# Head-weight products on VectorE in place of TensorE, and a written-out order with 86 idle transposes, in a four-layer graph kernel

## The chip, the cores and the metric

The kernel runs on the 8 cores of one Trainium2 chip, the same program on each, with 4 of the 32 graphs on every core and no exchange between cores. The metric is the device time in microseconds (us) of the slowest core. The kernel before has a median of 268.31 us over 3 runs (267.85 to 269.31).

## What is computed

For each of 32 graphs of 256 nodes with 256 features (`x`), four layers stand one behind another, each on the rectified layer norm of the running `x`, with its result added to `x`. All use one 256x256 adjacency. The parts that matter here:

```
h = relu(layernorm(x))                          # ahead of each of the four layers
# layer 0, one attention head: Wh = h W, logits e_src + e_dst, softmax, attn Wh
# layer 1, four heads (W_heads [4,256,256], a_heads [4,512]), then one output head:
Wh = einsum('bnf,hfo->bhno', h, W_heads)
f1 = einsum('bhno,ho->bhn', Wh, a[:, :O])       # source part of the logits
f2 = einsum('bhno,ho->bhn', Wh, a[:, O:])       # target part of the logits
e = leaky(f1[..., None] + f2[..., None, :]), masked by adj, softmax, then attn Wh, elu
# output head on the 4*256 features, elu, ffn, layernorm with gain and bias
# layer 2: messages summed over neighbours; layer 3: 8-head attention with Wq, Wk, Wv, Wo
```

The kernel forms `f1` and `f2` as `h (W_h a_h)`: it multiplies each head's 256x256 weight by its two attention vectors once, in the setup, which gives 8 columns of 256 numbers. These products are what the change moves.

## The kernel before, in words

**Slots.** A core's four graphs are slots 0 to 3. Each slot has two PSUM banks of 128x512 words, `bankA` and `bankB`, and buffers of its own in SBUF. A slot's work is a graph of some 150 named steps (`pass_steps`), each on one engine: `P` TensorE, `D` VectorE, `A` ScalarE, `G` GpSimd, `S` the queue of SyncE. I write a step as slot, name and number: 0.proj:5 is slot 0's sixth projection, 3.mix:5 is slot 3's sixth product of attention and values, w.spread:0 is a setup step.

**The setup.** Steps of slot `w` prepare the weights: split them into a high and a low part for the fp32r products (split0, split1, split5, lo1, lo5), transpose Wq, Wk, Wv, W2, Wo (wturn, whi, wlo), spread vectors over the partitions with four transposes of a broadcast column (spread), and form the products of weights with attention vectors. They use the two PSUM banks of slot 3 in turn (`SET_BANK`, `BANK_USES`: step n waits until the readers of step n-2 are done), so slot 3's first transposes (3.turn:0) wait for the last setup step on VectorE (bias, L1110 and L1111) and on ScalarE (gbet).

**The products in question.** For layer 0 (dots0) and for the output head (dots5) VectorE multiplies a weight tile with a spread vector and sums along the row in one instruction (`dots`, L1025), two tiles by two vectors. For the four heads TensorE does it: wt (L1376) transposes a head's weight, 4 transposes; wcopy (L862) copies them from PSUM to the tile `junk` on ScalarE; wdot (L1387) multiplies them with two columns of `acol`; wa (L1066) copies the result on VectorE; cols1 (L1071 to L1073) rounds all 8 columns for sdp. These tables name the setup's steps in their order on each engine:

```
    "P": [("aturn", 0), ("spread", 0), ("aturn", 2)] + [x for n in range(H1) for x in (("wt", n), ("wdot", n))] +
         [("wturn", 0), ("spread", 5)] +
         [("wturn", n) for n in range(2, 8)] + [("aturn", 1), ("bvo", 0), ("brows", 0), ("brows", 1)],
```

**The order.** `interleave` lays all steps out on five engines with a table of durations (`STEPS`, `SET_TIMES`, `ARRIVE`): at each moment it takes the step with the highest rank, where rank is the longest chain behind the step plus tabled offsets (`URGENT`, `FAVOUR`, `SET_FAVOUR`). The result is one list; `walk` goes through it once for each engine and emits that engine's steps. So each engine runs its steps strictly in this order, and a step that waits on a semaphore holds all that stand behind it on its engine. `WARM` puts a number of idle transposes (keep_busy, L1667, into a bank that nobody uses then) ahead of a TensorE step; there are 93.

**Steps that the text names.** stats, coef, norm, turn, hi, lo: layer norm, transposes of the normed rows, and their high and low parts. proj: products with W. sdp, sd, dst, edge, leak, logit, prob: logits and softmax numerators of an attention. pturn, pvals, mix: transposes of the numerators, their copy, product with the values. expo, elu, ehi, elast: the ELU and its two parts. eturn, eT, up, relu, down, ysum, x1: the feed-forward part. msg, mlo, self, nbr, x2: layer 2. q, k, v, qlo, klo, put, score, smax, sprob, spturn, spvals or spcopy, smix, oturn, wo, done: layer 3; put is the queue's rearrangement of the q and k parts, six DMAs each.

Of the kernel before, what the change touches and what calls it, by code (L numbers as in the profile page):

```python
# [329 lines left out]
def all_steps():  # L330
# [14 lines left out]
    for n in range(H1):  # L345
        need(SETUP, ("wcopy", n), ("wt", n))
        need(SETUP, ("wdot", n), ("wcopy", n), ("acols", 2))
        need(SETUP, ("wa", n), ("wdot", n))
# [1349 lines left out]
```

## Time and profile before

| | |
|---|---|
| median of 3 runs | 268.31 us (267.85 to 269.31) |
| the profiled execution's own time | 269.29 us |
| its span, first to last instruction, slowest core (core 1) | 267.5 us |
| spans of the 8 cores | 265.1 to 267.5 us |
| TensorE busy | 245.6 us, 92% of the span, x1762 |
| VectorE busy | 202.9 us, 76%, x678 |
| ScalarE busy | 182.0 us, 68%, x476 |
| GpSimd busy | 85.2 us, 32%, x152 |
| mean granted clock of TensorE | 1.000 on every core |
| the chain that ended last | PE 46%, DVE 21%, ACT 10%, issue 7%, POOL 5%, DVEq 5% |

PE is TensorE, DVE VectorE, ACT ScalarE, POOL GpSimd, SP SyncE. A row of the timeline gives the start in the span, the duration, the engine, the source line and the operation, output tile before `<-` and inputs behind it, with buffer numbers left out; in square brackets stands how long the engine was idle before it and what it waited for. Equal neighbours are merged with a count (x4). A matmul in fp32 is two passes, so a mix of four matmuls is x8 in the trace. A row of the windows gives start and end of a stretch, its length, and the busy time of each engine in it, with the granted clock of TensorE, the share of the DMA engines and GB/s behind. TensorE's idle transposes count as busy.

### The profile page before, as it was taken

To read this page: it belongs to the slowest core of one execution; us is meant where nothing else is said; L and a number is where in the kernel's file an instruction comes from. 1 tells how busy PE (TensorE), PEld (TensorE's weight loads), DVE (VectorE), ACT (ScalarE), POOL (GpSimd) and SP (SyncE) were. 2 spreads that over 40 slices of the span, in tenths; PEclk is the share of its full clock that TensorE was granted. 3 is DMA by queue.
4 is the path that set the end of the run, shared out by engine and by line. 5 is a ranking of instruction groups with operands and counts; after the bars stand their busy time and mean duration, and the time that the engine had idled before them with its cause. 6 is when DMAs were issued, how large, how long until landed. Compare 5 with 4: busy or idle time off the path is not lost.

```text
span 267.5 us, 5351 instructions; the slowest of 8 cores (265.1 to 267.5 us)
## 1 busy us (share of the span) xinstructions
PE 245.6 (92%) x1762; PEld 212.1 (79%) x1762; DVE 202.9 (76%) x678; ACT 182.0 (68%) x476; POOL 85.2 (32%) x152
## 2 busy tenths in 40 slices
...
DMA packets 10770, 13.48 MB, mean 50 GB/s; under 512 B 1233, under 2 KB 7414, under 8 KB 10742
## 3 DMA queue, kind: packets, MB, share of 16 engines
...
## 4 chain that ended last, share of the span: by engine, by line
PE 46%; DVE 21%; ACT 10%; issue 7%; POOL 5%; DVEq 5%; POOLq 2%; DMA 2%; ACTq 0%
PE bankA L1425 9%; PE bankB L1425 7%; PE bankB L1513 6%; DVE LG L1169 3%; PE bankA L1634 3%; PE bankB L1616 3%; DVE LG L1177 3%; PE bankA L1526 3%; DMA HN<-in_L_gnn_a_out 2%; PE bankA L1529 2%; PE bankB L1526 2%; ACT HN L902 2%; PE bankB L1667 2%; POOLq L791 2%; DVE EL L1025 2%
## 5 line engine op out<-in xcount | busy, mean ns | idle before, releaser
L823 POOL TENSOR_TENSOR STACKS<-EL,STACKS 128x256 fp32r<-128x256 f32 x24 | 18.9, 807 | 62.4 <-ACT STACKS L980 62.4
L933 ACT ACTIVATE PLAIN<-LG,NMX 128x256 f32<-128x256 f32 x48 | 23.9, 502 | 5.5 <-DVE NMX L1177 5.3
L902 ACT ACTIVATE HN<-PLAIN,NMR,RS 128x256 f32<-128x256 f32 x32 | 17.5, 595 | 8.4 <-POOL NMR L792 8.2
L1177 DVE CUSTOM_DVE_ANT_0 LG<-LG,LK 128x256 f32<-128x256 f32 x48 | 21.7, 492 | 1.8 <-ACT LK L925 1.3
L959 ACT ACTIVATE PT<-bankB 128x512 f32<-128x512 f32 x32 | 18.9, 590 | 2.3 <-PE bankB L1513 2.3
L1513 PE MATMUL bankB<-ident,PR 128*128 128x128 f32 x128 | 19.0, 277 | 1.4 <-DVE SMX L1314 0.8
L790 POOL TENSOR_TENSOR RS<-VE,minus_half 128x2 f32<-128x2 f32 x20 | 14.7, 736 | 14.0 <-DVE NM L1131 11.4
L925 ACT ACTIVATE LK<-LG 128x512 f32<-128x512 f32 x24 | 15.1, 628 | 3.8 <-DVE LG L1169 3.5
L1513 PEld LDWEIGHTS bankB<-ident,PR 128*128 128x128 f32 x128 | 14.1, 140 | 4.0 <-issue 2.5
L1529 PE MATMUL bankA<-UNDER,PT 128*128 128x256 f32 x64 | 15.6, 387 | 1.4 <-ACT PT L959 1.4
L947 ACT ACTIVATE PR<-LG,SMX 128x256 f32<-128x256 f32 x32 | 15.9, 501 | 1.0 <-DVE SMX L1314 0.5
L1124 DVE BATCH_NORM_STATS2 ST<-PLAIN 128x6 f32<-128x256 f32 x32 | 12.0, 417 | 5.5 <-DMA PLAIN<-in_x 4.7
L1526 PE MATMUL bankB<-PT,UNDER 128*128 128x256 f32 x64 | 15.4, 384 | 0.7 <-ACT PT L959 0.7
L947 ACT ACTIVATE PR<-LK,SMX 128x256 f32<-128x256 f32 x32 | 16.0, 506 | 0.0
L1169 DVE SCALAR_TENSOR_TENSOR LG<-bankA,SD,mask 128x256 f32<-128x256 f32 x32 | 13.8, 476 | 2.5 <-PE bankA L1497 2.3
L1526 PE MATMUL bankA<-PT,UNDER 128*128 128x256 f32 x64 | 15.3, 382 | 0.0
L980 ACT ACTIVATE STACKS<-EL 128x512 fp32r<-128x512 f32 x16 | 10.0, 628 | 7.5 <-DVE EL L1226 7.3
L1616 PE MATMUL bankB<-STACKS 96*128 96x256 f32 x64 | 14.4, 319 | 0.7 <-ACT PT L959 0.3
L1529 PEld LDWEIGHTS bankA<-UNDER,PT 128*128 128x128 f32 x64 | 11.7, 190 | 3.6 <-ACT PT L959 2.1
L1526 PEld LDWEIGHTS bankB<-PT,UNDER 128*128 128x128 f32 x64 | 11.7, 190 | 2.7 <-ACT PT L959 1.2
L1314 DVE CUSTOM_DVE_ANT_0 LK<-bankB,mask 128x256 f32<-128x256 f32 x32 | 12.1, 420 | 2.3 <-PE bankB L1616 2.1
L1425 PE MATMUL bankA<-w5h,STACKS 128*128 128x258 f32 x64 | 12.7, 291 | 0.8 <-DVE STACKS L1240 0.8
...
## 6 DMA issues: line engine op xcount, KB each, us to landing
...
```

The costliest lines, as they stand in the source:

```text
L823: ins = pool.tensor_tensor(EQ[s][:, c * H1 + e, :], EL[s][:, c, :], ER[s][:, e * K + c, :].bitcast(f32), ALU.subtract)
L902: ins = act.activation(HN[s][:, t, :], src[s][:, t, :], f, bias=NMR[s][:, t:t + 1], scale=RS[s][:, t:t + 1])
L933: ins = act.activation(PR[s][:, t, :], LG[s][:, t, :], ACT.Exp, bias=NMX[s][:, t:t + 1], scale=-1.0, accum_out=SUM[g % 2][s][:, t:t + 1])
L947: ins = act.activation(PR3[s][:, o, :], SG[h % 2][s][:, o, :], ACT.Exp, bias=SMX[h % 2][s][:, o:o + 1], scale=-1.0, accum_out=SUM3[s][:, t ...
L959: act.activation(side[s][:, :, :], two(bank), ACT.Copy).then_inc(pvals_up[s], 1)
L1169: ins = dve.scalar_tensor_tensor(LG[s][:, t, :], dst_bank(s, g)[:, 0:N], SD[s][:, t, h:h + 1], mask[:, t, :], ALU.add, ALU.add)
L1177: ins = dve.tensor_tensor_reduce(out=LG[s][:, t, :], in0=LG[s][:, t, :], in1=LK[s][:, t, :], scale=-SLOPE[g], scalar=3.0e38, op0=ALU.add, ...
L1425: last = pe.matmul(bank, stat(a, k), mov(b, k), start=(n == 0), stop=(n == len(ops) - 1))
L1513: last = pe.transpose(bank[:, j * N + t * P:j * N + (t + 1) * P], (PR if r < GATS else PR3)[s][:, t, j * P:(j + 1) * P], ident[:, :])
L1526: last = pe.matmul(gm_bank(s, g)[:, t * N:(t + 1) * N], VAL[s][:, j, c:c + P], PT[s][:, j, :], start=(j == 0), stop=(j == T - 1))
L1529: last = pe.matmul(bankA[s][:, t * D:(t + 1) * D], PT[s][:, j, t * P:(t + 1) * P], VAL[s][:, j, 0:D], start=(j == 0), stop=(j == T - 1))
L1616: last = pe.matmul(bankB[s][:, o * N:(o + 1) * N], QS[s][0:STACK, place_of(head), t * P:(t + 1) * P], KS[s][0:STACK, place_of(head), :], s ...
```

## The change

The four heads' products go to VectorE: the steps wt, wcopy, wdot, wa and cols1 are gone; spread:1 to spread:4 (four transposes each on TensorE) spread the two vectors of a head into a bank of slot 3, and dots1 (VectorE) multiplies the head's weight with them there, four instructions a head; dots1:3 also does cols1's rounding. The bank's next user waits for dots1: spread:3 for dots1:0, spread:4 for dots1:1, wturn:0 for dots1:2, spread:5 for dots1:3. The planner with its ranks is gone: `PLAN` lists each engine's steps, all 841 of them, and `interleave` only merges the lists. The order differs from the planner's in every stage. `WARM` has 86 idle transposes at other places.

```diff
-    "P": [("aturn", 0), ("spread", 0), ("aturn", 2)] + [x for n in range(H1) for x in (("wt", n), ("wdot", n))] +
+    "P": [("aturn", 0), ("spread", 0), ("aturn", 2)] + [("spread", 1 + h) for h in range(H1)] +
...
+PLAN = {
+    "P": """
+        w.aturn:0 w.spread:0 0.turn:0 w.aturn:2 0.proj:0 1.turn:0 w.spread:1 0.dst:0 1.proj:0 w.spread:2
...
-              ] + [x for n in range(H1) for x in ((("wt", n), [("wcopy", n)]), (("wdot", n), [("wa", n)]))] +
+              ] + [(("spread", 1 + h), [("dots1", h)]) for h in range(H1)] +
...
-WARM = {(SETUP, "spread", 0): 1, (SETUP, "aturn", 2): 6, (0, "turn", 0): 3, (0, "proj", 0): 15, (2, "dst", 0): 3,
-        (1, "mix", 0): 6, (3, "mix", 3): 6, (3, "eturn", 4): 15, (0, "turn", 4): 4, (3, "up", 0): 4,
-        (2, "msg", 0): 2, (2, "q", 0): 7, (0, "spturn", 1): 5, (3, "turn", 4): 2, (2, "score", 1): 2,
-        (0, "spturn", 3): 4, (2, "spturn", 0): 1, (3, "spturn", 2): 4, (2, "spturn", 5): 1, (1, "spturn", 7): 2}
+WARM = {(SETUP, "aturn", 0): 11, (0, "turn", 0): 13, (0, "proj", 0): 15, (1, "turn", 0): 2,
+        (1, "proj", 0): 1, (SETUP, "spread", 2): 9, (0, "mix", 0): 2, (2, "dst", 5): 3, (0, "turn", 4): 20,
+        (3, "up", 0): 1, (2, "msg", 0): 3, (1, "turn", 4): 1, (3, "turn", 4): 1, (0, "score", 3): 1,
+        (2, "score", 3): 1, (3, "spturn", 0): 1, (3, "smix", 0): 1}
...
-                def wa(_, n):
-
-                    dve.wait_ge(set_pe, nth("wdot", n))
-                    cols = SET_BANK["wdot", n][:, 0:2 * K].rearrange("p (k j) -> p k j", j=2)
-                    dst = WA1[:, :, :].rearrange("p k (j h) -> p k j h", h=H1)[:, :, :, n]
-                    dve.tensor_copy(dst, cols).then_inc(set_dve, 1)
-
-                def cols1(*_):
-
-                    dve.drain()
+                def dots1(_, h):
+
+                    dve.wait_ge(w1_in[h], 16)
+                    dve.wait_ge(set_pe, nth("spread", 1 + h))
+                    rows = two(SET_BANK["spread", 1 + h])
+                    dots([(WA1[:, t, j * H1 + h:j * H1 + h + 1], raw1[:, h, t, :], rows[:, j, :])
+                          for t in range(K) for j in range(2)])
+                    if h < H1 - 1:
+                        dve.sem_inc(set_dve, 1)
+                        return
                     dve.tensor_copy(a1w[:, :, 0, :], WA1[:, :, :])
```

In steps, three stretches of TensorE's order that the prediction speaks of, before and now:

```
before: 3.mix:4 2.eturn:4 1.down:0 2.up:0 0.turn:3 3.proj:5 0.msg:0 3.dst:5 1.turn:3 2.down:0 1.msg:0 3.pturn:5 0.nbr:0 3.mix:5 1.nbr:0 3.eturn:4
now:    3.mix:4 1.down:0 0.msg:0 2.eturn:4 3.proj:5 2.up:0 3.dst:5 0.nbr:0 1.turn:3 2.down:0 3.pturn:5 1.msg:0 3.mix:5 0.turn:4 3.eturn:4
before: 0.turn:4 3.up:0 0.q:0 3.down:0 2.turn:3 0.k:0 0.v:0 1.turn:4 2.msg:0 1.q:0 1.k:0 2.nbr:0 0.score:0 3.turn:3 1.v:0 3.msg:0
now:    3.up:0 1.nbr:0 3.down:0 0.q:0 2.turn:3 0.k:0 2.msg:0 0.v:0 1.turn:4 2.nbr:0 1.q:0 3.turn:3 0.score:0 1.k:0 0.score:1 2.turn:4 3.msg:0
before: 3.msg:0 2.turn:4 0.score:1 2.q:0 3.nbr:0 0.spturn:0
now:    3.msg:0 2.q:0 2.k:0 3.nbr:0 0.spturn:0
```

And of VectorE's, ahead of slot 3's start:

```
before: 0.stats:1 wa:2 1.rinv:0 1.x0:0 2.rinv:0 1.stats:1 wa:3 cols1 0.lo:1 dots5:0
now:    0.stats:1 1.rinv:0 dots1:2 dots1:3 2.sd:0 0.lo:1 2.edge:0 1.x0:0 2.logit:0 1.stats:1 dots5:0
before: 0.logit:3 bob 1.pnorm:1 1.edge:2 0.pnorm:3 0.edge:4 bias 0.elu:1
now:    1.pnorm:1 1.edge:2 0.elu:0 0.logit:3 1.logit:2 bob bias 0.pnorm:3 1.edge:3 1.elu:0 0.edge:4
```

TensorE at the head of the program, as its instructions stand (L1361 and L1373 are aturn, L1351 and L1363 spread:0, L1436 and L1426 0.turn:0, L1667 and L1657 the idle transposes), before:

```order
L1361 MATMUL bankA3<-ident,LG3 128x4
L1667 MATMUL bankB2<-ident 128x128
L1351 MATMUL bankB3<-ident,acol 128x128 x4
L1667 MATMUL bankB2<-ident 128x128 x6
L1361 MATMUL bankA3<-ident,HN3 128x20
L1667 MATMUL bankB2<-ident 128x128 x3
L1436 MATMUL bankA0<-ident,HN0 128x128 x4
L1667 MATMUL bankB0<-ident 128x128 x15
```

and now:

```order
L1657 MATMUL bankB2<-ident 128x128 x11
L1373 MATMUL bankA3<-ident,LG3 128x4
L1363 MATMUL bankB3<-ident,acol 128x128 x4
L1657 MATMUL bankB2<-ident 128x128 x13
L1426 MATMUL bankA0<-ident,HN0 128x128 x4
L1373 MATMUL bankA3<-ident,HN3 128x20
L1657 MATMUL bankB0<-ident 128x128 x15
```

Eleven idle transposes now stand ahead of everything, and slot 0's transposes ahead of the second aturn, whose input comes by DMA.

VectorE behind slot 0's second layer norm statistics (L1124 and L1136; L1193 and L1205 are 1.rinv:0, L1204 1.x0:0, L1066 wa:2, L1038 dots1:2), before:

```order
L1124 BN_STATS ST0<-PLAIN0 128x6 x2
L1127 BN_AGGR MV0<-ST0 128x2 x2
L1066 COPY WA1<-bankA3 128x4
L1193 RECIPROCAL RI0_1<-SUM0_1 128x2
L1196 TENSOR_TENSOR RI0_1<-RI0_1,linked 128x2
L1204 SCALAR_TENSOR_TENSOR PLAIN1<-bankA1,RI0_1,PLAIN1 128x256 x2
```

and now:

```order
L1136 BN_STATS ST0<-PLAIN0 128x6 x2
L1139 BN_AGGR MV0<-ST0 128x2 x2
L1205 RECIPROCAL RI0_1<-SUM0_1 128x2
L1208 TENSOR_TENSOR RI0_1<-RI0_1,linked 128x2
L1038 ISA junk,WA1<-UNDER0,bankB3 128x256
L1038 ISA WA1 128x1
```

Where one small copy stood, the first of dots1:2's four instructions now stands (each is the multiply-and-sum and the read of its sum), and slot 1's x0 comes after dots1:2 and dots1:3.

TensorE around slot 3's last ELU (L1529 and L1519 are 3.mix:5, L1538 and L1528 3.eturn:4, L1436 and L1426 0.turn:4, L1548 and L1538 3.up:0), before, behind 1.nbr:0:

```order
L1667 MATMUL bankB1<-ident 128x128 x15
L1538 MATMUL bankB3<-ident,EL3 128x128 x4
L1667 MATMUL bankA3<-ident 128x128 x4
L1436 MATMUL bankB0<-ident,HN0 128x128 x4
L1667 MATMUL bankA0<-ident 128x128 x4
L1548 MATMUL bankA3<-UNDER3,wup 128x256 x4
```

and now:

```order
L1519 MATMUL bankA3<-UNDER3,PT3 128x256 x4
L1657 MATMUL bankB3<-ident 128x128 x20
L1426 MATMUL bankB0<-ident,HN0 128x128 x4
L1528 MATMUL bankB3<-ident,EL3 128x128 x4
L1657 MATMUL bankA3<-ident 128x128
L1538 MATMUL bankA3<-UNDER3,wup 128x256 x4
```

0.turn:4 has moved ahead of 3.eturn:4, and 20 idle transposes stand between it and 3.mix:5.

## Rows read from the trace of the kernel before

**Rows 1.** Windows of the span: bounds, length, busy time (count) of each engine

```profile
10.00:35.37 25.37, 23.06 (x167) 21.46 (x166) 18.77 (x70) 19.55 (x47) 11.30 (x18) 1.00 0.57 162
35.37:68.16 32.79, 30.95 (x174) 25.03 (x172) 29.38 (x101) 25.11 (x58) 8.22 (x10) 1.00 0.00 1
...
88.30:156.97 68.67, 65.39 (x407) 57.99 (x405) 51.04 (x156) 47.98 (x117) 28.98 (x44) 1.00 0.00 1
156.97:199.99 43.02, 40.47 (x269) 35.99 (x270) 29.28 (x81) 20.71 (x46) 24.78 (x52) 1.00 0.17 38
...
207.65:264.90 57.25, 55.20 (x579) 45.18 (x577) 46.68 (x173) 44.93 (x152) 2.65 (x6) 1.00 0.34 78
```

**Rows 2.** Timeline, VectorE's last bias instruction and TensorE's 3.turn:0

```profile
67.74 0.42 DVE L1111 TENSOR_SCALAR ffnb<-bankB 128x256 f32<-128x256 f32 x1
...
68.30 0.63 PE L1436 MATMUL bankA<-ident,HN 128*128 128x128 f32 x4
```

**Rows 3.** Timeline, 165 to 206 us, steps of slot 3's chain and the waits

```profile
165.61 0.38 PE L1497 MATMUL bankA<-ident,SD 128*128 128x128 f32 x2
...
169.79 0.19 ACT L933 ACTIVATION_READ_ACCUMULATOR PLAIN<-LG,NMX 128x1 f32 x1
...
171.12 0.60 PE L1513 MATMUL bankB<-ident,PLAIN 128*128 128x128 f32 x4
...
172.52 1.99 PE L1529 MATMUL bankA<-UNDER,PT 128*128 128x256 f32 x8
...
175.30 1.80 PE L1667 MATMUL bankB<-ident 128*128 128x128 f32 x15
177.47 0.66 PE L1538 MATMUL bankB<-ident,EL 128*128 128x128 f32 x4 [0.37 <-DVE EL L1233]
...
181.82 0.84 ACT L986 ACTIVATE PT<-bankA,bcol 128x256 f32<-128x256 f32 x2 [1.89 <-PE bankA L1548]
...
183.62 0.59 PE L1557 MATMUL bankB<-wdown,PT 128*128 128x256 f32 x2
...
186.31 0.68 DVE L1253 TENSOR_TENSOR LK<-bankB,EL 128x512 f32<-128x512 f32 x1
...
202.88 0.60 PE L1436 MATMUL bankB<-ident,HN 128*128 128x128 f32 x4
...
203.57 0.93 PE L1667 MATMUL bankA<-ident 128*128 128x128 f32 x7
205.18 0.39 PE L1425 MATMUL bankA<-HH,wqh 128*128 128x256 f32 x1 [0.68 <-DVE HL L1144]
```

**Rows 4.** Groups by line, busy us, mean ns: wt, wdot and wa

```profile
L1376 PE MATMUL bankB<-ident,UNDER 128*128 128x128 f32 x16 | 2.4, 275 | 0.0
...
L1387 PE MATMUL bankA<-acol,junk 128*128 128x2 f32 x32 | 3.9, 243 | 0.9 <-ACT junk L862 0.9
...
L1066 DVE COPY WA<-bankA 128x4 f32<-128x4 f32 x4 | 0.6, 149 | 1.1 <-PE bankA L1387 1.0
```

**Rows 5.** Timeline, VectorE's dots0 and 0.edge:0 and dots5, with GpSimd's subtractions

```profile
5.60 0.42 DVE L1025 CUSTOM_DVE_ANT_0 junk<-UNDER,bankB 128x256 f32<-128x256 f32 x1 [0.67 <-DMA UNDER<-in_L_gnn_W]
...
6.97 0.08 DVE L1025 DVE_READ_ACCUMULATOR2_ANT WA<- 128x1 f32 x1
...
16.66 1.27 POOL L774 TENSOR_TENSOR w1l<-UNDER,w1h 128x512 fp32r<-128x512 f32 x1 [2.02 <-ACT w1h L877]
...
17.55 0.88 DVE L1169 SCALAR_TENSOR_TENSOR LG<-bankA,SD,mask 128x256 f32<-128x256 f32 x2
...
35.81 4.03 POOL L780 TENSOR_TENSOR w5l<-UNDER,w5h 128x512 fp32r<-128x512 f32 x3 [0.54 <-ACT w5h L894]
...
37.39 1.40 DVE L1025 CUSTOM_DVE_ANT_0 EL<-UNDER,EL 128x256 f32<-128x256 f32 x1
```

**Rows 6.** Timeline, TensorE's idle transposes ahead of 0.proj:0

```profile
9.70 3.24 PE L1667 MATMUL bankB<-ident 128*128 128x128 f32 x15
```

**Rows 7.** Timeline of SyncE's queue, the six DMAs of a put, 212 to 216 us

```profile
212.14 4.02 SPq L748 DMA_DIRECT2D STACKS<-PARTS  x6
```

More of the change, by code:

```diff
@@ L344, in all_steps @@
     need(SETUP, ("dots5", 0), ("arows5", 0))
[L345 to L348, printed above, removed]
+    for h in range(H1):
+        need(SETUP, ("spread", 1 + h), ("acols", 2))
+        need(SETUP, ("dots1", h), ("spread", 1 + h))
     need(SETUP, ("acols", 0), ("aturn", 0))
@@ L431, in share, with planned @@
     return SHARED.get(step[0], 0)
+def planned(word):
+    s, step = word.split(".")
+    name, arg = step.split(":")
+    return SETUP if s == "w" else int(s), (name, int(arg))
 def interleave(after):
-    follow = {x: [] for x in after}
-    for x in after:
-        for b in after[x]:
-            follow[b].append(x)
-    chain = {}
-    for x in reversed(list(after)):
-        chain[x] = max([delay(x[1], y[1]) + chain[y] for y in follow[x]], default=times(x[1])[0])
+    left = {e: [planned(word) for word in words.split()][::-1] for e, words in PLAN.items()}
@@ L457, in interleave @@
-    for x in after:
-        if not missing[x]:
-            enable(x)
-    for _ in after:
-        start, e = min((max(free[e], min(able[e].values())), e) for e in "PDAGS" if able[e])
-        x = max((y for y in able[e] if able[e][y] <= start), key=rank)
-        start = max(able[e][x], free[e] - beside(last[e], x))
-        del able[e][x]
-        last[e] = x
-        busy = times(x[1])[0]
-        late[x] = share(x[1]) * max(0, min(loud - start, busy / (1 - share(x[1]))))
-        if x[1][0] in LOUD or busy > 2000 and e == "G":
-            loud = start + busy
-        free[e] = start + busy + late[x] + ISSUE[e]
-        began[x] = start
-        order.append((start, len(order), x))
-        for y in follow[x]:
-            missing[y] -= 1
-            if not missing[y]:
-                enable(y)
@@ L477, in interleave @@
-    return [x for _, _, x in sorted(order)]
-WARM = {(SETUP, "spread", 0): 1, (SETUP, "aturn", 2): 6, (0, "turn", 0): 3, (0, "proj", 0): 15, (2, "dst", 0): 3,
-        (1, "mix", 0): 6, (3, "mix", 3): 6, (3, "eturn", 4): 15, (0, "turn", 4): 4, (3, "up", 0): 4,
-        (2, "msg", 0): 2, (2, "q", 0): 7, (0, "spturn", 1): 5, (3, "turn", 4): 2, (2, "score", 1): 2,
-        (0, "spturn", 3): 4, (2, "spturn", 0): 1, (3, "spturn", 2): 4, (2, "spturn", 5): 1, (1, "spturn", 7): 2}
+    while any(left.values()):
+        able = []
+        for e in "PDAGS":
+            if left[e] and all(b in began for b in after[left[e][-1]]):
+                x = left[e][-1]
+                ready = max([began[b] + delay(b[1], x[1]) for b in after[x]] + [arrives(x)])
+                able.append((max(ready, free[e] - beside(last[e], x)), e))
+        start, e = min(able)
+        x = left[e].pop()
+        last[e], began[x], free[e] = x, start, start + times(x[1])[0] + ISSUE[e]
+        order.append((start, len(order), x))
```

187 lines of the change are left out of this document (98 added, 89 removed), and 3 rows, old and new, of the table URGENT.

## The prediction

> **What bounds the kernel now.** I read the windows of the span first, cut at the places where one thing hands over to the next [rows 1]. From 10 to 68.16 us VectorE is the fullest but for TensorE: idle 25.37 - 18.77 = 6.6 us before 35.37 and 32.79 - 29.38 = 3.4 us after it, while TensorE is idle 2.3 and 1.8. From 88.30 on TensorE is the engine: idle 3.3 of 68.7 us, then 2.6 of 43.0, then 2.1 of 57.3, with its idle transposes counted as busy. The granted clock is 1.00, the 2.4 GHz level, in every window, so the clock changes no term below.
>
> Next, where slot 3 enters. Its first transposes start at 68.30, right behind the last bias row of VectorE, which runs 67.74 to 68.16 [rows 2]: slot 3's PSUM banks serve the setup until then. So what sets VectorE's pace before 68 sets slot 3's start. Then slot 3's own chain at the end of the GAT stage [rows 3]: its steps are ready well before TensorE takes them. 3.dst:5 starts at 165.61 behind 0.msg:0; the softmax numerators of 3.prob:5 are done at 169.98, their transposes start at 171.12; 3.relu:0 is done at 182.66, 3.down:0 starts at 183.62; that ends about 185.5, and VectorE adds it at 186.31. 3.msg:0 stands at the bound 199.99 of [rows 1].
>
> **The change part by part.**
>
> *The products.* TensorE loses 16 transposes (2.4 us) and 32 narrow passes (3.9 us) [rows 4]; it gains four times four transposes of the same size, 2.4 us. Net 3.9 us less work, in a stretch where it waits anyway, and ScalarE loses four copies where it has room. VectorE loses four copies, 0.6 us [rows 4], and gains four heads of four multiply-and-sum instructions. The row nearest to these is dots0:0, the same instruction with the same operands, one in SBUF and one in PSUM: from 5.60 to 7.05, 1.45 us a head [rows 5]. The upper bound is dots5:0: two of its four took 1.40 in place of 0.42 us beside GpSimd's subtractions of w5 (35.81 to 39.84) [rows 5], which makes 1.45 + 2 x 0.98 = 3.4 us a head. I take 1.45, as the edge step, the nearer row with its one operand from PSUM, took 0.44 us a pass beside GpSimd's w1 subtraction [rows 5], and it has as many elements as the pass of 0.42. So +5.8 - 0.6 = +5.2 us (bound 13.0) of VectorE work; the a1w rounding that ended cols1 stays.
>
> The Trainium skill (SBUF — State Buffer, section Who interferes with whom) has a rule for this: a VectorE instruction with at most one SBUF input does not contend with GpSimd, one with two SBUF inputs does. By it the sum has 5.2 us, against 13.0 if the long dots5 row were the pattern; the rows of this case agree with it, as dots5 has both operands in SBUF and the edge step has not.
>
> *VectorE's balance up to the bias.* The order puts two steps of about 0.9 us (0.pnorm:3, 0.edge:4) behind the bias and one (1.logit:2) ahead of it: about 0.9 us less. So 5.2 - 0.9 = +4.3 us of work against 10.0 us of idle time. Two of the new steps stand where VectorE waited for slot 0's round trip, the other two behind 0.stats:1, so I take 5.0 of the 6.6 idle us before 35.37 as filled and 0.8 of the 3.4 behind: 4.3 - 5.8 = **-1.5 us** at 68.30. Bounds: +4.3 (no wait filled) and -5.7 (every wait filled). What is late there: slot 2, as 2.sd:0 stands behind dots1:3 and its rounding; and 2.dst:0, wturn:2 and 0.proj:1 are queued on TensorE behind spread:5, whose bank is free only when dots1:3 has read it. Slot 2 has time: it is slot 3 that closes each stage.
>
> *Idle transposes.* Ahead of 0.proj:0 there are 39 in place of 25, at 3.24/15 = 0.216 us there [rows 6]. TensorE has nothing else to do there than wait for slot 0's norm, so I cost them at nothing; if that cover is short, 15 x 0.216 = 3.2 us at most, on slot 0 alone. Elsewhere 0.12 us each [rows 3]; after 88 us there are 33 in place of 59, fewer by 3 us, in waits that stay or go with what they wait for, so nothing by themselves.
>
> *From 0.proj:5 to 3.proj:5.* 0.msg:0 goes ahead of 3.proj:5 and 2.up:0 behind it. 3.msg:0, the same form, ran from 199.99 to 202.88 [rows 1, 3], 2.9 us; 2.up:0 has eight passes like 3.mix:5, 1.9 us [rows 3]. So **+1.0 us**. The 3.3 idle us before it I leave as they are.
>
> *From 3.proj:5 to 3.msg:0,* slot 3's chain. 3.dst:5 waits behind 2.up:0 in place of 0.msg:0: -1.0. 3.pturn:5 goes ahead of 1.msg:0: 171.12 - 169.98 = -1.1. 3.mix:5 goes behind 1.msg:0: it stood 1.4 us behind its transposes, now 0.4 + 2.9 = 3.3: +1.9. 3.eturn:4 keeps its place in time: before, 15 transposes and a wait filled the 2.9 us that expo and ELU took; now 20 transposes (2.4) and 0.turn:4 do [rows 3]. 3.down:0 goes ahead of 0.q:0: 183.62 - 182.66 = -0.9. 3.ysum:0 no longer stands behind 0.qlo:0, as 0.q is later: 186.31 - 185.5 = -0.8. Sum **-1.9 us**; bounds 0 (each wait finds another cause) and -3.8 (1.msg costs nothing).
>
> *From 3.msg:0 to 0.spturn:0.* Before, TensorE waited for slot 2's low part: 203.57 + 0.93 with idle transposes, then 0.68 idle, 1.6 us in all [rows 3]. Now 2.turn:4 stands ahead of 3.msg:0, so 2.q:0 finds its input; but 1.v:0 (half of a msg, 1.45) goes behind and 0.score:1 and 2.turn:4 (0.7) ahead: -1.6 + 0.7 = **-0.9 us**, bounds +0.7 and -1.6.
>
> *SyncE.* 2.put:0 goes ahead of 1.put:1. A put is six DMAs, 4.0 us of issue [rows 7], so 1.put:1 lands that much later; 1.spcopy:1 waits for it, behind slot 3's k steps on VectorE. I cost it at nothing; without that cover it is 4 us on slot 1, with three others to work on.
>
> *The rest,* 57.25 us of attention from 207.65 to 264.90 [rows 1], has the same work; I change nothing.
>
> Sum: -1.5 + 1.0 - 1.9 - 0.9 = -3.3 us. The profiled execution has 267.5 us of span and 1.8 around it, 269.29 in all, 1.0 above the median of the runs, 268.31. Off the median: **265.0 us**.
>
> **The rivals.**
>
> *VectorE cannot take it (slower).* If dots1 does not fall into waits, the bias comes 4.3 us later and slot 3 with it. For it: between 35.37 and 68.16 VectorE is 90% busy, and dots1:2 and dots1:3 in a row hold 0.lo:1, 2.sd:0 and 2.edge:0 for 3 us. Against it: 6.6 us of idle time where the steps stand. Time: 265.0 + 5.8 = 270.8. The sum changes sign where VectorE fills under 2.5 of the 10.0 idle us. The Trainium skill (Perfetto Trace Analysis, section Optimizing Scalar/DVE Operations) says that when VectorE is saturated it may make sense to move work from it to ScalarE; by that rule this change, which goes the other way, ends here, and the 90% row agrees with it while the 74% of the window before does not.
>
> *Nothing moves.* The early gain is lost as TensorE reaches 3.turn:0 no sooner (the order puts 1.mix:1 ahead of it), and slot 3's steps find VectorE or GpSimd busy where TensorE kept them waiting. Then -1.5 and -1.9 drop out: 265.0 + 3.4 = 268.4. For it: 3.mix:5 was made later.
>
> *More goes.* The new order also halves TensorE's other idle time from 88.30 to 199.99, 3.3 + 2.6 us [rows 1]: 265.0 - 2.9 = 262.1. For it: 26 fewer idle transposes there. Against: no row shows what the other waits would meet.
>
> **How the numbers follow.** Forecast 45% (263 to 267 by itself), more 15%, nothing 18%, slower 22%. A measurement of this kernel can tell about 0.5%, 1.3 us. Faster by more: 0.60; within: 0.18; slower: 0.22. The range 261.0 to 269.8 takes in the forecast, the larger gain and no change, and leaves out most of the slower case and the far end of the larger one.
>
> **What would show it.** Right: dots1 at 1.4 to 1.6 us a head; bias end near 66.6; 3.pturn:5 within 0.3 us of 3.prob:5; no idle before 2.q:0; 0.spturn:0 near 204.3. Wrong: the bias past 69, VectorE idle under 3 us from 10 us to the bias and yet slot 3 late; or 3.turn:0 waiting on TensorE's own queue; or 0.spturn:0 early and the attention longer than 58 us.

## The result and the profile after

The changed kernel takes 264.62 us (median of 4 runs, 264.15 to 265.28), the one before 268.61 us on the same chip (267.85 to 269.31): a ratio of 0.9856, 95% interval 0.9829 to 0.9883. The profiled execution took 264.15 us, its slowest core 262.4 us. So 4.0 us went, where 3.3 were forecast. The number holds; of the six stretches that the forecast put a term on or left at nothing, only one came out as it said, and that one by another step than the forecast named. Executions in a slower state, in which the cores of one die show a lower granted clock, are left out of every median and ratio in this text.

The page of the changed kernel first (busy time of each engine, then the span in 40 slices), and two cores of the list of cores:

```profile
PE 242.0 (92%) x1723; PEld 208.3 (79%) x1723; DVE 211.0 (80%) x706; ACT 179.1 (68%) x472; POOL 83.6 (32%) x152
...
PEclk9999999979999999999999999999999999999999
```

```profile
core 0: 261.2 us, clock 0.993
...
core 6: 262.4 us, clock 0.993
```

The clock was granted in full on every core before; now each shows a mean of 0.99, and the one 7 in the row of slices (52.5 to 59 us) is where core 6 fell to the lower level of 1.2 GHz (from 52.0 us on). VectorE, which took the products over, is busy 80% of the span.

Next the windows of core 6, the slowest, cut at the events of [rows 1] (start of dots5:0, end of the bias, 0.proj:5, 3.proj:5, 3.msg:0, 0.spturn:0, last wo), with 3.turn:0 added; the columns are those of [rows 1]:

```profile
10.00:34.40 24.40, 20.74 (x141) 17.60 (x139) 22.26 (x89) 16.41 (x38) 8.04 (x12) 1.00 0.52 165
34.40:66.74 32.34, 29.59 (x156) 24.15 (x156) 28.75 (x109) 23.93 (x59) 10.73 (x16) 0.95 0.00 1
69.67:87.36 17.69, 16.82 (x103) 14.20 (x101) 15.63 (x57) 15.14 (x40) 2.83 (x4) 1.00 0.01 1
87.36:154.40 67.04, 65.17 (x405) 57.98 (x404) 54.29 (x157) 47.09 (x116) 26.93 (x45) 1.00 0.00 1
154.40:198.06 43.66, 39.04 (x262) 34.78 (x261) 31.12 (x86) 21.16 (x47) 30.63 (x60) 1.00 0.17 37
198.06:204.68 6.62, 6.62 (x47) 6.08 (x46) 5.25 (x15) 3.07 (x9) 0.00 (x0) 1.00 0.49 103
204.68:259.75 55.07, 52.98 (x563) 43.43 (x561) 45.78 (x171) 45.50 (x153) 2.65 (x6) 1.00 0.38 86
```

The lengths beside those of before [rows 1, 2], slowest core against slowest core:

| stretch | before | after | difference | forecast |
|---|---|---|---|---|
| start to 3.turn:0 | 68.30 | 69.67 | +1.4 | -1.5 |
| to 0.proj:5 | 20.00 | 17.69 | -2.3 | 0 |
| to 3.proj:5 | 68.67 | 67.04 | -1.6 | +1.0 |
| to 3.msg:0 | 43.02 | 43.66 | +0.6 | -1.9 |
| to 0.spturn:0 | 7.66 | 6.62 | -1.0 | -0.9 |
| to the end of the last wo | 57.25 | 55.07 | -2.2 | 0 |
| sum | 264.90 | 259.75 | -5.1 | -3.3 |

The first two belong together: the new order puts 1.mix:1 and 1.dst:3, 1.89 and 0.38 us of TensorE, ahead of 3.turn:0. Behind 3.turn:0 these lengths agree to 0.2 us on all eight cores of either kernel; up to it they differ, 65.9 to 68.3 us before and 67.7 to 69.7 now. In the kernel before the difference comes from the head: 0.proj:0 starts at 10.34 to 12.70 us, and from there to 3.turn:0 every core takes 55.6 us. In the changed kernel 0.proj:0 starts at 10.8 on every core, and from there it takes 56.9 to 58.9. So on the slowest core the head gave 1.9 us, and the stretch behind it cost 3.3. (The profiled execution of before stands 0.7 us above its median, that of after 0.5 below, hence 5.1 here and 4.0 between the medians.)

**The products.** One head of dots1, then dots1:3 with its rounding, and what GpSimd, TensorE and ScalarE do beside it (timeline of the changed kernel):

```profile
24.83 0.42 DVE L1038 CUSTOM_DVE_ANT_0 junk<-UNDER,bankB 128x256 f32<-128x256 f32 x1
...
26.20 0.08 DVE L1038 DVE_READ_ACCUMULATOR2_ANT WA<- 128x1 f32 x1
26.22 3.72 POOL L794 TENSOR_TENSOR w1l<-UNDER,w1h 128x512 fp32r<-128x512 f32 x3
...
27.54 0.41 DVE L1038 CUSTOM_DVE_ANT_0 EL<-UNDER,bankA 128x256 f32<-128x256 f32 x1
...
28.04 0.72 DVE L1084 CAST a1w<-WA 128x16 fp32r<-128x16 f32 x1
28.83 1.15 DVE L1086 TENSOR_TENSOR a1w<-WA,a1w 128x16 fp32r<-128x16 f32 x1
30.03 0.65 PE L1363 MATMUL bankA<-ident,acol 128*128 128x128 f32 x4 [1.92 <-DVE a1w L1086]
```

From 24.83 to 26.28 is 1.45 us a head, and dots1:3 takes no more beside GpSimd's subtractions (26.22 to 29.94). But the two tiny instructions behind it, of 16 columns, end only with GpSimd's row, and TensorE stands 1.92 us at spread:5, whose bank they hold.

**The head.** The idle transposes ahead of 0.proj:0 and its first pass, against [rows 6]:

```profile
8.66 1.86 PE L1657 MATMUL bankB<-ident 128*128 128x128 f32 x15
10.78 0.39 PE L1415 MATMUL bankA<-w0h,HH 128*128 128x258 f32 x1 [0.26 <-DVE HL L1156]
```

They end at 10.52, and 0.proj:0 starts 0.05 us behind its input, which 0.lo:0 has ready at 10.73. The same 15 transposes took 3.24 us before and take 1.86 now.

**Slot 3's entry.** Bias, brows:1, gbet and 3.turn:0 in the same timeline:

```profile
66.33 0.41 DVE L1123 TENSOR_SCALAR ffnb<-bankB 128x256 f32<-128x256 f32 x1
67.28 0.60 PE L1363 MATMUL bankA<-ident,bcol 128*128 128x128 f32 x4
67.72 1.89 PE L1516 MATMUL bankB<-PT,UNDER 128*128 128x256 f32 x8
...
68.51 0.59 ACT L880 ACTIVATE gbet<-bankA 128x512 f32<-128x512 f32 x1
69.45 0.38 PE L1487 MATMUL bankA<-ident,SD 128*128 128x128 f32 x2
69.67 0.60 PE L1426 MATMUL bankA<-ident,HN 128*128 128x128 f32 x4
```

The bias ends at 66.74, as forecast (66.6). 3.turn:0 does not follow it: gbet, which also has to free its bank, ends at 69.10, since brows:1 now stands behind 1.mix:1, and 0.mix:2 and 0.dst:4 are queued ahead as well.

**Slot 3's chain** behind 3.proj:5 (154.40), to set against [rows 3]:

```profile
162.76 0.38 PE L1487 MATMUL bankA<-ident,SD 128*128 128x128 f32 x2
...
165.50 1.99 PE L1547 MATMUL bankB<-wdown,PT 128*128 128x256 f32 x8 [0.94 <-ACT PT L999]
...
166.71 0.20 ACT L946 ACTIVATION_READ_ACCUMULATOR PLAIN<-LG,NMX 128x1 f32 x1
...
167.33 0.60 PE L1503 MATMUL bankB<-ident,PLAIN 128*128 128x128 f32 x4
...
170.56 1.89 PE L1519 MATMUL bankA<-UNDER,PT 128*128 128x256 f32 x8
...
179.49 1.99 PE L1547 MATMUL bankB<-wdown,PT 128*128 128x256 f32 x8
...
181.59 0.69 DVE L1265 TENSOR_TENSOR LK<-bankB,EL 128x512 f32<-128x512 f32 x1 [0.21 <-PE bankB L1547]
```

3.pturn:5 starts 0.42 us behind the last numerators (2.down:0 is in its way), 3.down:0 0.05 behind the relu, and ysum is the row at 181.59. From 3.proj:5 to ysum it was 186.31 - 156.97 = 29.34 us, and is 181.59 - 154.40 = 27.19. Then the chain loses it again:

```profile
189.49 0.25 DVE L1139 BATCH_NORM_AGGREGATE MV<-ST 128x2 f32<-128x6 f32 x2
...
189.76 1.41 POOL L827 TENSOR_TENSOR EL<-PLAIN,bob 128x256 f32<-128x256 f32 x2
...
191.13 0.19 POOL L807 TENSOR_TENSOR NM<-zero,MV 128x2 f32<-128x2 f32 x1
...
192.80 1.09 ACT L915 ACTIVATE HN<-PLAIN,NMR,RS 128x256 f32<-128x256 f32 x2 [0.52 <-POOL NMR L812]
...
194.57 0.60 PE L1426 MATMUL bankA<-ident,HN 128*128 128x128 f32 x4
...
196.93 0.68 DVE L1156 TENSOR_TENSOR HL<-bankA,HH 128x512 fp32r<-128x512 f32 x1
```

Slot 3's statistics are ready at 189.74, but GpSimd is still at 1.coef:4 (its bob rows) and starts 3.coef:3 at 191.13; 3.turn:3 (194.57) then waits behind 1.q:0, and 3.lo:3 (196.93) on VectorE. From ysum to 3.msg:0 it takes 16.47 us where it took 13.68 [rows 1, 3].

### The profile page after: what moved, and what is told of

Its sections match the earlier page's. It is cut to its first block, busy times and chain, and to the rows that moved or that the text cites. A ratio compares the mean times of both kernels' runs of the same rounds, so it can differ in the third digit from the quotient of the medians.

```text
span 262.4 us, 5298 instructions; the slowest of 8 cores (261.2 to 262.4 us)
## 1 busy us (share of the span) xinstructions
PE 242.0 (92%) x1723; PEld 208.3 (79%) x1723; DVE 211.0 (80%) x706; ACT 179.1 (68%) x472; POOL 83.6 (32%) x152
## 4 chain that ended last, share of the span: by engine, by line
PE 48%; DVE 18%; issue 11%; POOL 9%; ACT 6%; POOLq 4%; DVEq 4%; ACTq 0%
PE bankA L1415 8%; PE bankB L1503 7%; PE bankB L1415 6%; PE bankA L1516 3%; PE bankA L1624 3%; PE bankB L1606 3%; PE bankA L1519 3%; DVE LG L1189 3%; POOLq L811 2%; DVE EL L1038 2%; PE bankB L1516 2%; POOL EL L827 2%; ACT PLAIN L946 2%; POOL EL L835 2%; DVE LG L1181 2%
## 5 line engine op out<-in xcount | busy, mean ns | idle before, releaser
L843 POOL TENSOR_TENSOR STACKS<-EL,STACKS 128x256 fp32r<-128x256 f32 x24 | 17.9, 766 | 59.1 <-ACT STACKS L993 59.1
L1189 DVE CUSTOM_DVE_ANT_0 LG<-LG,LK 128x256 f32<-128x256 f32 x48 | 20.8, 474 | 1.7 <-ACT LK L938 1.0
L807 POOL TENSOR_TENSOR NM<-zero,MV 128x2 f32<-128x2 f32 x16 | 3.3, 208 | 40.0 <-DVE MV L1139 40.0
L1136 DVE BATCH_NORM_STATS2 ST<-PLAIN 128x6 f32<-128x256 f32 x32 | 12.0, 417 | 4.8 <-DMA PLAIN<-in_x 3.9
L1519 PE MATMUL bankA<-UNDER,PT 128*128 128x256 f32 x64 | 15.5, 385 | 0.3 <-ACT PT L972 0.2
L1657 PE MATMUL bankB<-ident 128*128 128x128 f32 x77 | 12.3, 313 | 1.6 <-POOL ident L787 1.6
L1519 PEld LDWEIGHTS bankA<-UNDER,PT 128*128 128x128 f32 x64 | 11.7, 190 | 2.3 <-ACT PT L972 0.8
L1516 PEld LDWEIGHTS bankA<-PT,UNDER 128*128 128x128 f32 x64 | 11.8, 190 | 2.2 <-ACT PT L972 0.8
```

Source lines behind the costliest of these rows:

```text
L843: ins = pool.tensor_tensor(EQ[s][:, c * H1 + e, :], EL[s][:, c, :], ER[s][:, e * K + c, :].bitcast(f32), ALU.subtract)
L1189: ins = dve.tensor_tensor_reduce(out=LG[s][:, t, :], in0=LG[s][:, t, :], in1=LK[s][:, t, :], scale=-SLOPE[g], scalar=3.0e38, op0=ALU.add, ...
L1516: last = pe.matmul(gm_bank(s, g)[:, t * N:(t + 1) * N], VAL[s][:, j, c:c + P], PT[s][:, j, :], start=(j == 0), stop=(j == T - 1))
L1519: last = pe.matmul(bankA[s][:, t * D:(t + 1) * D], PT[s][:, j, t * P:(t + 1) * P], VAL[s][:, j, 0:D], start=(j == 0), stop=(j == T - 1))
```

## The experiments

Each ratio is against the kernel before on the same chip. Not all runs were on one chip, so two of them are best compared by their ratios; between medians of different chips half a microsecond says little. PLAN rows are given as steps that change places.

**1 and 2. The two halves of the change, one at a time.** old_products keeps the new order and puts the products back on TensorE; old_order keeps the old order and moves the products to VectorE.

```diff
  old_products
-   1.turn:0 spread:1 0.dst:0 1.proj:0 spread:2 spread:3 1.dst:0
+   1.turn:0 wt:0 0.dst:0 wdot:0 1.proj:0 wt:1 1.dst:0 wdot:1
...
-   1.rinv:0 dots1:2 dots1:3 2.sd:0
+   1.rinv:0 wa:2 wa:3 cols1:0 2.sd:0
  old_order
-   wt:0 wdot:0 0.dst:0 wt:1 2.turn:0 1.proj:0 wdot:1
+   spread:1 0.dst:0 spread:2 2.turn:0 1.proj:0
...
-   1.stats:1 wa:3 cols1:0
+   1.stats:1 dots1:3
```

> The changed kernel's written-out order and its 86 idle transposes, with the products of the kernel before put back (wt and wdot on TensorE, wcopy on ScalarE, wa and cols1 on VectorE; the nine idle transposes ahead of spread:2 stand ahead of wdot:1). Theory of the order: the gain of 3.7 to 4 us comes from the order of the later stages, so this kernel keeps it: 264 to 265.5 us. Rival, the work taken off TensorE: TensorE is the engine that is full from start to end, and it has 3.9 us more work here, so this stands near the kernel before: 267.5 to 269 us.

> The order of the kernel before, step by step, and its 93 idle transposes, with the products on VectorE: each wt becomes its spread, each wa its dots1, wdot, wcopy and cols1 go. Theory of the order: the products alone give nothing, or cost up to 4.3 us where VectorE cannot take them: 268 to 272 us. Rival, the work taken off TensorE: most of the gain is here: 264.5 to 266 us.

old_products: 268.25 us, ratio 0.998 (0.9962 to 0.9999). old_order: 272.30 us, ratio 1.012 (1.0095 to 1.0144). Neither half, as put here, gives the gain. The stretches tell them apart better than the totals. From 3.turn:0 to 0.proj:5 and on to 3.proj:5, old_products takes 17.69 and 67.04 us, the changed kernel's figures, and old_order 20.00 and 68.71, those of before. So these stretches go by the order alone. When they begin goes by order and products together: 3.turn:0 is at 73.56 in old_products and 71.45 in old_order, 69.67 in the changed kernel and 68.30 before. In old_order dots1:3 stands late on VectorE, and spread:5 waits for its bank:

```profile
36.18 0.17 DVE L1086 CAST a1w<-WA 128x16 fp32r<-128x16 f32 x1
36.43 0.18 DVE L1088 TENSOR_TENSOR a1w<-WA,a1w 128x16 fp32r<-128x16 f32 x1
36.66 1.08 PE L1365 MATMUL bankA<-ident,acol 128*128 128x128 f32 x4 [2.62 <-DVE a1w L1088]
```

(These two instructions take 0.17 and 0.18 us where none of GpSimd's subtractions runs beside them.) Every core of old_order also falls to the lower clock once at 34 to 38 us, about where this wait is, and three fall once before it, at 19 to 21 us; how much of the 3.4 us is the wait's and how much the clock's was not tried apart. In old_products VectorE stands 6.35 us at wa:3, which asked for a fairer trial:

```profile
32.84 0.17 DVE L1141 COPY WA<-bankA 128x4 f32<-128x4 f32 x1 [6.35 <-PE bankA L1462]
```

**3. old_products_b.** The products on TensorE again, where they wait less.

```diff
-   0.mix:0 2.proj:0 wdot:2 1.pturn:0 wt:3 1.mix:0 wdot:3 wturn:0
+   0.mix:0 wdot:2 2.proj:0 wt:3 1.pturn:0 wdot:3 1.mix:0 wturn:0
...
-   1.rinv:0 wa:2 wa:3 cols1:0 2.sd:0 0.lo:1
+   1.rinv:0 wa:2 2.sd:0 0.lo:1 wa:3 cols1:0
```

> As old_products, with the products put where they wait less: wdot:2, wt:3 and wdot:3 earlier on TensorE (wdot:3 ahead of 1.mix:0), wa:3 and cols1 behind 0.lo:1 on VectorE, the nine idle transposes left out. In old_products VectorE stood 6.35 us at wa:3 for wdot:3, and that kernel reached 3.turn:0 3.9 us after the changed one; behind 3.turn:0 all stages but the attention took as long as in the changed kernel. Theory, that the products on TensorE cost their own time (3.9 us of work and the round trip over ScalarE) wherever they stand: 266.5 to 268 us. Rival, that only the place of wa:3 cost it, and the products may stay on TensorE in this order: 264 to 265.5 us.

267.54 us, ratio 0.9946 (0.9919 to 0.9972): as the theory had it. 3.turn:0 is at 71.69, 2.0 us behind the changed kernel, and the next two stretches are again 17.68 and 67.07. So the new order by itself gives 0.5%, and with the ratio 0.9856 of the changed kernel the move of the products is worth 0.9%, 2.4 us, in it; in the old order it costs 1.2%, 3.4 us. (Part of old_products' lateness was the clock: its two cores without a fall reach 3.turn:0 at 70.1, as the two of old_products_b do, at 70.0 and 70.3.)

**4. round_apart.** The rounding as a step of its own, out of GpSimd's way.

```diff
-                    if h < H1 - 1:
-                        dve.sem_inc(set_dve, 1)
-                        return
+                    dve.sem_inc(set_dve, 1)
+
+                def cols1(*_):
+
+                    dve.drain()
                     dve.tensor_copy(a1w[:, :, 0, :], WA1[:, :, :])
...
-   2.sd:0 0.lo:1 2.edge:0 1.x0:0
+   2.sd:0 0.lo:1 2.edge:0 cols1:0 1.x0:0
```

> The changed kernel with the rounding of dots1:3 (cast and subtraction of a1w) as a step of its own behind 2.edge:0. In the changed kernel these two take 0.72 and 1.15 us beside GpSimd's subtractions of w1, hold spread:5's bank, and TensorE waits 1.9 us ahead of spread:5, after which its granted clock is at 1.2 GHz for some 3 us. Theory, that this wait is on the path: cast and subtraction back to 0.45 us together, no clock fall before 56 us, the bias at 64.5 to 65.5, time 262.5 to 263.5 us. Rival, that VectorE is the bound there and the same work just comes later, or that the stages behind absorb it: 264 to 265 us.

263.31 us, ratio 0.9788 (0.9761 to 0.9814): faster than both kernels, and its interval lies below that of the changed one. Its timeline:

```profile
26.27 3.75 POOL L797 TENSOR_TENSOR w1l<-UNDER,w1h 128x512 fp32r<-128x512 f32 x3
...
30.39 0.18 DVE L1089 CAST a1w<-WA 128x16 fp32r<-128x16 f32 x1
30.64 0.17 DVE L1091 TENSOR_TENSOR a1w<-WA,a1w 128x16 fp32r<-128x16 f32 x1
```

spread:5 starts at 28.10 in place of 30.03, without the wait of 1.92 us. The expected clock did not come: five cores still show falls between 41 and 56 us. So it is the wait that was on the path.

**5. no_idle.** All 86 idle transposes left out (`WARM = {}`).

> The changed kernel without any of its 86 idle transposes. Theory, that they stand in waits and keep TensorE's granted clock at its upper level: without them the clock is at 1.2 GHz in the head of the program and again behind 0.turn:4, and the time is 266 to 269 us. Rival, that they only fill or even lengthen waits: 263.5 to 265 us.

268.67 us, ratio 0.999 (0.9966 to 1.0014): without them the whole gain is gone. In the head 1.proj:0 starts at 15.69 in place of 14.88, although 0.proj:0 starts earlier. Behind 3.mix:5, where the changed kernel has 20 of them, the windows of no_idle show the lower level on its slowest core; core 5, below it, kept the upper level from 3.proj:5 to 3.msg:0:

```profile
174.00:182.00 8.00, 5.25 (x15) 4.14 (x16) 4.50 (x10) 2.07 (x6) 6.36 (x11) 0.63 0.00 1
...
154.71:198.39 43.68, 36.35 (x238) 32.10 (x236) 31.11 (x86) 21.13 (x47) 30.62 (x60) 1.00 0.17 37
```

On the slowest core 3.up:0 takes 3.78 us, 1.99 in the changed kernel, and 3.proj:5 to 3.msg:0 is 46.23 us in place of 43.66. Core 5 has no idle transposes there either and takes 43.68, the changed kernel's figure. So these 2.6 us are the clock's, and the 20 transposes are worth them by keeping it up.

**6. before_few_idle.** The kernel before without the 28 idle transposes behind its 3.msg:0.

```diff
-        (2, "msg", 0): 2, (2, "q", 0): 7, (0, "spturn", 1): 5, (3, "turn", 4): 2, (2, "score", 1): 2,
-        (0, "spturn", 3): 4, (2, "spturn", 0): 1, (3, "spturn", 2): 4, (2, "spturn", 5): 1, (1, "spturn", 7): 2}
+        (2, "msg", 0): 2}
```

> The kernel before without the 28 idle transposes that it has behind 3.msg:0 (7 at 2.q:0, 21 in the attention), nothing else changed. Behind 0.spturn:0 the changed kernel took 55.1 us where the one before took 57.25, with 5 idle transposes in place of 21. Theory, that these take TensorE's time (1.8 us in the attention): 1.2 to 2 us faster than before, the attention 55.4 to 56 us. Rival, that they stand in waits, and it is the order that shortens the attention: within 0.5 us of the kernel before, the attention still 57 us.

268.93 us, ratio 0.9981 (0.9959 to 1.0002), the attention 57.26 us, of which TensorE is idle 4.1 us in place of 2.1. The rival holds: these stood in waits, and the change's smaller number of them is not what shortened the attention.

**7 and 8. after_idle and apart_idle.** Idle transposes in the waits that come before the fall of the clock, in the changed kernel and in round_apart.

```diff
+        (SETUP, "spread", 5): 13, (1, "proj", 1): 8, (SETUP, "wturn", 4): 10,
...
+        (1, "proj", 1): 8, (SETUP, "wturn", 4): 10,
```

> The changed kernel with idle transposes in the three waits of TensorE ahead of its clock fall: 13 at spread:5, 8 at 1.proj:1, 10 at wturn:4 (1.9, 1.1 and 1.4 us of waiting). Theory, that the waits let the granted clock fall to 1.2 GHz for about 3 us, between 31 and 41 or 50 and 55 us, and that this is on the path: clock 1.00 on every core, 3.turn:0 some 1.3 us earlier, 263 to 263.6 us. Rival, that VectorE sets the pace there and the clock costs nothing: 264.3 to 265 us.

> round_apart (263.31 us) with 8 idle transposes at 1.proj:1 and 10 at wturn:4. In round_apart five or six cores still show the clock at 1.2 GHz for 3 us behind the wait at wturn:4 or 1.proj:1; the cores that do not reach 3.turn:0 1.4 us earlier. Theory: clock 1.00 on every core, 262 to 262.8 us. Rival, that the transposes themselves hold up what stands behind them: 263.3 us or more.

after_idle: 263.99 us, ratio 0.9799 (0.9769 to 0.9829). apart_idle: 263.97 us, ratio 0.9806 (0.977 to 0.9841). The clock does what was expected; here the window of the changed kernel behind its wait at wturn:4, then the same steps in after_idle:

```profile
50.73:56.08 5.35, 5.35 (x29) 4.66 (x29) 3.83 (x15) 2.33 (x6) 0.00 (x0) 0.68 0.00 0
```

```profile
50.72:56.00 5.28, 4.94 (x33) 4.33 (x34) 4.99 (x18) 3.66 (x10) 0.00 (x0) 1.00 0.00 0
```

The time follows little. after_idle's interval just touches that of the changed kernel: 0.6% between the ratios, 0.6 us between the medians, 0.2 between the slowest cores (262.2 us). apart_idle gains nothing on round_apart, though 3.turn:0 comes at 67.0 to 67.3 on every core of its profiled execution.

What a fall costs depends on where it comes, and the cores of one execution show it. In round_apart, the cores without a fall reach 3.turn:0 at 67.3 us (one, whose head was late, at 68.0), those with a fall at 41 to 43 us at 67.3 to 67.5, and those with one at 51 us at 68.8; these are the slowest. In the changed kernel it is 68.3 to 68.4 us with a fall at 42 to 43, 69.67 on core 6, the slowest, with one at 52.0, and 69.04 on core 5, with one at 31.2 and one at 51.7. So the late fall goes with 1.3 to 1.4 us on the core that sets the time, and the one ten microseconds earlier with nothing. Core 0 of the changed kernel has a fall at 30.4 us, behind the wait at spread:5, and 3.turn:0 at 67.79, earlier than the 68.2 to 68.7 of after_idle, which has none there. Whether the added transposes hold up the steps behind them was not tried apart.

**9 and 10. attn_old and attn_new.** The order of the last stage, swapped between the kernels from the start of 0.spturn:0 on.

```diff
  attn_old
-   0.spturn:0 1.v:0 1.score:0 0.score:2 2.v:0 1.score:1
+   1.v:0 0.spturn:0 0.score:2 2.v:0 1.score:0 0.spturn:1
  attn_new
-   0.spturn:0 2.k:0 0.score:2 2.v:0 1.score:0 0.spturn:1
+   2.k:0 0.spturn:0 1.score:0 0.score:2 2.v:0 1.score:1
```

> The changed kernel up to where 0.spturn:0 starts in its trace; from there every engine's steps, and SyncE's puts, stand in the order of the kernel before, without idle transposes. Theory, that the order of the attention is what shortened it (55.07 for 57.25 us from 0.spturn:0 to the last wo): 266.3 to 267 us, the stretch 57 us again. Rival, that the work which is already done when it begins decides: 264.5 to 265.3 us, the stretch 55 to 55.6 us.

> The counterpart: the kernel before up to where 0.spturn:0 starts in its trace, products on TensorE, and from there the order of the changed kernel, without idle transposes. Theory, that the order of the attention is what shortened it: 266.3 to 267.3 us, the stretch from 0.spturn:0 some 55.2 us. Rival: 268.3 to 269 us.

attn_old: 266.77 us, ratio 0.9906 (0.9884 to 0.9928). As 1.v:0 changes sides of 0.spturn:0, I compare from 3.msg:0 to the end of the last wo: the windows of before, after and attn_old.

```profile
199.99:264.90 64.91, 62.18 (x622) 51.34 (x622) 51.15 (x188) 48.85 (x163) 4.93 (x10) 1.00 0.38 87
```

```profile
198.06:259.75 61.69, 59.60 (x608) 49.51 (x606) 51.02 (x184) 48.57 (x162) 2.65 (x6) 1.00 0.39 88
```

```profile
198.37:262.61 64.24, 60.01 (x603) 49.02 (x601) 50.83 (x184) 48.61 (x162) 2.66 (x6) 1.00 0.38 87
```

The old order of this stage costs 2.55 of the 3.2 us (64.24 to 64.27 on all eight cores, 61.69 to 61.83 in the changed kernel); the ratios, whose intervals just miss each other, differ by 0.5%, 1.3 us. attn_new came out slower than before, 269.98 us, ratio 1.0043 (1.0026 to 1.0061), which neither theory had. Behind 3.q:0 core 1 takes 46.96 us, where before takes 48.96 (215.94 to 264.90) and after 46.97. But from 3.msg:0 to 3.q:0 it is 17.8 us in place of 15.95, with 3.7 us of TensorE idle in place of 1.5. Together seven of the eight cores take 64.75 to 64.83 us from 3.msg:0 on, 0.1 less than before, and on the eighth, the slowest, the clock falls and they take 67.41:

```profile
228.00:238.95 10.95, 9.13 (x79) 7.43 (x79) 7.18 (x33) 8.48 (x31) 0.00 (x0) 0.84 0.29 63
```

So the last stage's order pays behind the changed kernel's earlier stages and not behind those of the kernel before. Which step of the hand-over does it was not tried.

**11. turn3_early.** Slot 3 let in earlier in the changed kernel.

```diff
-   1.dst:3 1.mix:1 brows:1 0.mix:2 0.dst:4 3.turn:0 2.proj:4 3.proj:0
+   1.dst:3 brows:1 1.mix:1 3.turn:0 0.mix:2 0.dst:4 3.proj:0 2.proj:4
...
-   0.pvals:2 1.prob:2 1.expo:0 2.vals:2 gbet:0
+   gbet:0 0.pvals:2 1.prob:2 1.expo:0 3.hi:0 2.vals:2
```

> The changed kernel with slot 3 let in earlier: brows:1 ahead of 1.mix:1, 3.turn:0 ahead of 0.mix:2 and 3.proj:0 ahead of 2.proj:4 on TensorE; gbet, 3.hi:0 and 3.vals:0 earlier on ScalarE, 3.lo:0 on VectorE. In the changed kernel the bias ended at 66.74 as forecast, but 3.turn:0 started at 69.67, behind ScalarE's gbet (until 69.10) and 0.mix:2 and 0.dst:4. Theory of the prediction, that slot 3's entry sets the end: 3.turn:0 at 67.3 to 67.7 and 3.proj:0 about 2 us earlier, 262.6 to 263.6 us. Rival, that TensorE's queue is full there and only its sum of work and waits counts: 264.2 to 265.2 us.

265.43 us, ratio 0.987 (0.9848 to 0.9892): no gain. 3.turn:0 is at 67.73, 1.9 us earlier, and 0.proj:5 at 88.06, 0.7 us later than in the changed kernel (slowest core against slowest core, both with a fall of the clock at 52 us). From 0.proj:5 on the stretches are those of the changed kernel. So slot 3's entry does not set the end; when TensorE's queue gets to 0.proj:5 does.

**12. before_head.** The head of the changed kernel's TensorE order in the kernel before.

```diff
-   aturn:0 spread:0 aturn:2 0.turn:0 0.proj:0
+   aturn:0 spread:0 0.turn:0 aturn:2 0.proj:0
...
-WARM = {(SETUP, "spread", 0): 1, (SETUP, "aturn", 2): 6, (0, "turn", 0): 3, (0, "proj", 0): 15,
+WARM = {(SETUP, "aturn", 0): 11, (0, "turn", 0): 13, (0, "proj", 0): 15,
```

> The kernel before with the head of the changed one on TensorE: aturn:2 behind 0.turn:0, and 11, 13 and 15 idle transposes ahead of aturn:0, 0.turn:0 and 0.proj:0 in place of 1, 6, 3 and 15; the rest of its order and its 68 other idle transposes stay. In the kernel before, aturn:2 waits for rows that land late on some cores, the 15 transposes stand behind it, and 0.proj:0 starts 0.06 to 1.5 us behind the end of 0.lo:0, on six of eight cores over 0.5 us; in the changed kernel 0.05 us on all. Theory, that this lateness goes through to the end, as every later step of a core in the kernel before keeps it: 0.proj:0 within 0.1 us of 0.lo:0, 267 to 268 us. Rival, that VectorE's queue takes it up: 268.5 to 269.2 us.

268.36 us, ratio 0.9976 (0.9955 to 0.9996). 0.proj:0 follows 0.lo:0 within 0.1 us on every core, and a quarter of a per cent is gained, less than the 1.4 us of the profiled core. In the profiled execution, the longest of the twelve, two of the eight cores show a fall of the clock there (mean 0.994) and reach 0.proj:1 at 36.2 and 37.5 us, the others by 34.7; what takes the rest of the gain in the others is not shown.

## Why the prediction was right in its sum and not in its steps

- **The products' price on VectorE** was right: 1.45 us a head, beside GpSimd too. VectorE's idle time up to dots5:0 went from 6.6 to 24.40 - 22.26 = 2.1 us, 4.5 filled where 5.0 were taken, and the bias came 1.4 us earlier, where 1.5 were forecast. (From the start to the bias VectorE's work rose by 3.6 us, where 4.3 were taken, and its idle time fell by 5.0, where 5.8 were: two small misses that cancel.) The rule of the Trainium skill that stood beside it (SBUF — State Buffer, section Who interferes with whom) agrees, and with its other half as well: there copies and casts, and a tensor_tensor with both inputs in SBUF, can contend. The rounding is such a pair, and took 0.72 and 1.15 us in place of 0.18 and 0.17. I had left it out ("the a1w rounding that ended cols1 stays"): it stays, but moved beside GpSimd, and round_apart shows 0.7% between the ratios for that, 1.3 us between the medians.
- **"what sets VectorE's pace before 68 sets slot 3's start"**, the step under the first term, failed: forecast -1.5, measured +1.4. 3.turn:0 came at 69.67, behind gbet and TensorE's own queue, which the text had named as the sign of being wrong. And turn3_early shows that the start of slot 3 does not set the end.
- **"the clock changes no term below"** failed too. It was read from the kernel before, whose cores show no fall up to the end of the last wo; every core of the changed kernel shows one before 56 us, and on the slowest it goes with 1.3 us of the first term.
- **TensorE's 3.9 us less work, costed at nothing**, was the wrong ledger. In the new order the move of the products is worth 2.4 us (old_products_b); with the products on TensorE, VectorE waits 2.0 and 3.3 us ahead of 2.sd:0 and 0.lo:1 in that run. Whether TensorE's own work or the round trip over three engines makes it was not tried apart. In the old order the move costs 3.4 us: there "VectorE cannot take it" is the true case, at 272.3 us where 270.8 was given, with a wait of 2.62 us at spread:5's bank as the text had feared, and a fall of the clock about there. The Trainium skill's rule on a saturated VectorE (Perfetto Trace Analysis, section Optimizing Scalar/DVE Operations) has the sign of that run and not that of the changed kernel; the order decides which.
- **Idle transposes at nothing:** right for the 28 behind 3.msg:0, wrong for the head. In the kernel before, 0.proj:0 started 1.4 us behind its input on the profiled core (11.27 to 12.70), as the 15 stood in its way at 0.216 us each; now, with 24 others ahead of them in place of 10, they take 0.12 us each and end before the input is there. The head of the changed kernel by itself gives 0.24% (before_head). And the changed kernel's 86 carry 1.3% (no_idle, 0.999 against 0.9856), by the clock behind 3.mix:5 above all.
- **0.proj:5 to 3.proj:5, +1.0:** measured -1.6. The two moves are there, 0.msg:0 ahead and 2.up:0 behind, but the idle time, left as it was ("The 3.3 idle us before it I leave as they are"), fell from 3.3 to 67.04 - 65.17 = 1.9 us, and the idle transposes from six, 0.8 us, to three, 0.5 us. That is the rival "More goes", in this stretch. old_products and old_products_b have the same length, so the order does it; which of its moves was not tried.
- **3.proj:5 to 3.msg:0, -1.9:** the chain to ysum gave -2.15, close to the forecast, though 3.dst:5 gave only 0.3 of its 1.0. Then 2.8 us were lost from ysum to 3.msg:0, of which 1.3 to 1.coef:4 on GpSimd and 0.6 to 1.q:0. I stopped the chain at ysum.
- **3.msg:0 to 0.spturn:0, -0.9:** measured -1.0, and nothing idle before 2.q:0, as forecast. But the work that came in is 2.k:0, and not 1.v:0, which now stands behind 0.spturn:0 and so outside the stretch. Both are twelve passes, 1.4 us, so the sum held by luck.
- **The attention, "the same work; I change nothing":** -2.2, and the order's, behind the new hand-over (attn_old: 2.55 us back; attn_new: 0.1 us by itself). TensorE's idle time in it is 2.1 us in both, but idle transposes, which stand in waits there, are 21 with 3.6 us before and 5 with 1.4 us now.

The misses, stretch by stretch, are +0.6 up to 0.proj:5, -2.6, +2.5, -0.1 and -2.2 us, -1.8 in all on the profiled executions; between the medians 0.7 us are missing. The two largest, of opposite sign, cancelled, and so did +2.9 and -2.3 on both sides of 3.turn:0; the sum was right by luck as much as by its steps.
